# The LoRA correction of the gate tile moves from behind the up unit to behind its own gate unit, and Silu moves with it

## The diff under test

In three of the four tiles of each loop body (k = 2, 4, 6), the three gate LoRA matmuls stand behind the gate unit, ahead of the up unit, and increment a semaphore of their own; the three of up stay behind the up unit. The tile of k = 0, the first tile of a group and the last half tiles keep all of theirs together. Silu of the three tiles is taken on that semaphore during the up unit, where it stood behind the up unit's LoRA, ahead of the rounding of the next factors. The product with up now waits for up's LoRA by itself. PE waits for the split factors ahead of the gate's LoRA, thus one unit earlier.

```diff
@@ ScalarE, pairs
                         if k == 0:
                             begin_piece(g * NPIECE + i, 256)
+                        elif k % 2 == 0:
+                            act.wait_ge(gate_lora_done, g * 15 + i * 3 + k // 2)
+                            silu_pair(g * FT + (i * 4 + (1 + k // 2)), 1 + k // 2)
                         if k % 2 == 1:
                             q = i * 4 + (1 + k // 2)
                             paired(q)
                             if late:
                                 round_b(g * LN_B + q + 1, 2 * P)
-                                silu_pair(g * FT + q, 1 + k // 2)
+                            if k == 1:
+                                silu_pair(g * FT + q, 1)
+                            if late:
                                 round_unit(8 + at * 8 + k, half + (i - at) * 4)
                             else:
-                                silu_pair(g * FT + q, 1 + k // 2)
                                 round_b(g * LN_B + q + 1, 2 * P)
                             round_act(g * FT + q, 1 + k // 2, act_hi[:, bass.ds(q, 1), :])
@@ VectorE, product
                 dve.wait_ge(silu_done, q + 1)
+                dve.wait_ge(lora_done, q + 1)
@@ TensorE, ffn
-                        if k % 2 == 0:
+                        if k == 0:
+                            up(base + i * 8, 5, 1)
+                            lora_pair(1, g * LN_B + q)
+                        elif k % 2 == 0:
                             up(base + i * 8, 5 + k, 1 + k // 2)
-                            lora_pair(1 + k // 2, g * LN_B + q)
+                            lora(up_ps[(1 + k // 2) % 2], b_stack[:, :, P:2 * P], t_gu[:, 1, :, :]).then_inc(lora_done, 1)
                         else:
                             gate(base + i * 8, 5 + k, g * FT + q + 1, 2 + k // 2)
+                            if k < 7:
+                                pe.wait_ge(b_split, g * LN_B + q + 3)
+                                lora(gate_ps[k // 2 % 2], b_stack[:, :, 0:P], t_gu[:, 0, :, :]).then_inc(gate_lora_done, 1)
```

More of the change, by code:

```diff
@@ L197, in build @@
         unit_done, x_used, delta_done = sem("unit_done"), sem("x_used"), sem("delta_done")
-        lora_done = sem("lora_done")
+        lora_done, gate_lora_done = sem("lora_done"), sem("gate_lora_done")
         q_step, weff_stored, piece_stored = sem("q_step"), sem("weff_stored"), sem("piece_stored")
```

## The program it belongs to

```python
def lora_add(base, inp, A, B):
    Ab = A[layer_idx][lora_indices]
    Bb = B[layer_idx][lora_indices]
    t = jnp.einsum('bri,bni->bnr', Ab, inp)
    return base + jnp.einsum('bor,bnr->bno', Bb, t) * SCALE
gate = lora_add(jnp.einsum('bnh,fh->bnf', x, W_gate), x, A_gate, B_gate)
up = lora_add(jnp.einsum('bnh,fh->bnf', x, W_up), x, A_up, B_up)
act = jax.nn.silu(gate) * up
down = lora_add(jnp.einsum('bnf,hf->bnh', act, W_down), act, A_down, B_down)
...
x = x + down          # first layer
x = x + x @ w_eff.T   # second layer; w_eff is a 32-code quantization of its weight, plus a LoRA delta
```

## Baseline

| | kernel before |
|---|---|
| time, median of 3 | 1748.78 us |
| profiled execution: its time / its span | 1746.01 us / 1744.4 us |
| TensorE (PE) busy | 1730.3 us, 99% |
| VectorE (DVE) busy | 1445.7 us, 83% |
| ScalarE (ACT) busy | 646.2 us, 37% |
| chain that ended last | PE 93%, SPq 2%, DVE 2%, DMA 2% |
| granted TensorE clock | 1.0 of full speed |

### Its profile

One profiled execution on the slowest core, in us unless ns is written; L12 is line 12 of the kernel. 1 busy time (PEld: TensorE's weight loads), 2 busy tenths in 40 slices (PEclk: granted clock), 3 DMA queues, 4 the chain that ended last, 5 costly groups with the idle time before them and its releaser, 6 DMA issues.

```text
span 1744.4 us, 28011 instructions
## 1 busy us (share of the span) xinstructions
PE 1730.3 (99%) x7997; PEld 1443.9 (83%) x7997; DVE 1445.7 (83%) x2958; ACT 646.2 (37%) x911; POOL 160.9 (9%) x298
## 2 busy tenths in 40 slices
PE   8999999999999999999999999999999999999999
PEld 6788888888888888888888888888888888888887
DVE  7798897988988888987988888888988888886553
ACT  6343344224433334225333343234333343222331
POOL 6010101011000001011001010101000010000000
PEclk9999999999999999999999999999999999999999
DMA  6766545555555545455565545455544545445553
GB/s 196 215 192 189 171 139 172 164 162 154 175 177 168 176 133 180 154 169 154 174 183 167 161 140 189 159 164 158 166 138 147 150 143 180 152 139 185 193 194 101
DMA packets 176223, 288.72 MB, mean 166 GB/s; under 512 B 21994, under 2 KB 121466, under 8 KB 174826
## 3 DMA queue, kind: packets, MB, share of 16 engines
q1 hardware_dynamic: 163578, 256.58, 46.2%
q0 software_dynamic: 12576, 31.46, 7.4%
HBM read 266.39 MB, written 43.84 MB: 178 GB/s over the span
## 4 chain that ended last, share of the span: by engine, by line
PE 93%; SPq 2%; DVE 2%; DMA 2%; issue 1%; ACT 0%; DVEq 0%; ACTq 0%
PE gate_ps L1338 8%; PE gate_ps L1339 8%; PE gate_ps L1340 8%; PE up_ps L1338 8%; PE up_ps L1340 8%; PE up_ps L1339 8%; PE t_wide L1338 6%; PE t_wide L1339 6%; PE t_wide L1340 6%; PE out_ps L1338 6%; PE out_ps L1339 6%; PE out_ps L1340 6%; PE gate_ps L1368 2%; PE up_ps L1368 2%; DMA w_raw<-w_in 1%
## 5 line engine op out<-in xcount | busy, mean ns | idle before, releaser
L657 ACT ACTIVATE w_hi<-w_raw 128x1024 fp32r<-128x1024 f32 x320 | 340.8, 1066 | 769.6 <-DMA w_raw<-w_in 238.9
L925 DVE TENSOR_TENSOR w_lo<-w_raw,w_hi 128x1024 fp32r<-128x1024 f32 x298 | 364.4, 1223 | 142.8 <-ACT w_hi L657 138.7
L1045 DVE COPY_PREDICATED room<-q_mask,code_ps 128x256 f32<-128x256 uint8 (+1 forms) x840 | 362.7, 481 | 9.4 <-issue 4.7
L1338 PE MATMUL gate_ps<-x_both,w_hi 128*128 128x512 f32 (+1 forms) x704 | 274.1, 389 | 0.0
L1339 PE MATMUL gate_ps<-x_both,w_hi 128*128 128x512 f32 (+1 forms) x704 | 274.1, 389 | 0.0
L1039 DVE TENSOR_SCALAR q_mask<-room,thr 128x256 uint8<-128x256 f32 (+1 forms) x840 | 272.7, 366 | 0.7
L1340 PE MATMUL gate_ps<-x_both,w_lo 128*128 128x512 f32 (+1 forms) x704 | 273.2, 388 | 0.0
L1338 PE MATMUL up_ps<-x_both,w_hi 128*128 128x512 f32 x664 | 258.6, 390 | 0.8 <-DVE w_lo L925 0.8
L1340 PE MATMUL up_ps<-x_both,w_lo 128*128 128x512 f32 x664 | 258.4, 389 | 0.0
L1339 PE MATMUL up_ps<-x_both,w_hi 128*128 128x512 f32 x664 | 258.3, 389 | 0.0
L1340 PEld LDWEIGHTS gate_ps<-x_both,w_lo 128*128 128x128 f32 x704 | 132.2, 188 | 27.9
(11 more groups left out here) (194 smaller groups left out, 2357.0 us busy)
## 6 DMA issues: line engine op xcount, KB each, us to landing
w_raw<-w_in SPq DMA_DIRECT2D x267, 512.0 KB, 3.9
b_raw<-bgu_gathered SPq DMA_DIRECT2D x172, 96.0 KB, 2.0
b_raw<-bgu_gathered SPq DMA_DIRECT2D x258, 64.0 KB, 2.1
w_raw<-weff_scratch SPq DMA_DIRECT2D x32, 512.0 KB, 4.3
bgu_gathered<-bgu_in SPq DMA_DIRECT2D x24, 352.0 KB
x_scratch<-x POOLq DMA_DIRECT2D x32, 256.0 KB, 3.5
out<-x SPq DMA_DIRECT2D x31, 256.0 KB, 2.1
ad_gathered<-ad_in SPq DMA_DIRECT2D x32, 192.0 KB
```

The source lines that it names most:

```text
L657: return nc.scalar.activation(dst, src, ACT.Copy)
L925: done = nc.vector.tensor_tensor(by_tile(w_lo, c % SLOTS), raw_by_tile(c, last), f32(by_tile(w_hi, c % SLOTS)), ALU.subtract)
L1045: add(lambda: nc.vector.copy_predicated(target, q_mask[:, 2 * (i % 3) + chain, 0:width], code_of.to_broadcast([P, width])), after=0, befor ...
L1338: mm(out_ap, w_hi_ap, m_hi, start=start, stop=False)
```

## Forecast, written ahead of the run

The prediction took TensorE to bound the kernel: 0 for the matmuls, nothing from Silu, 0 to +2 us for last-body stalls, less what some of the 5.4 us of waits may give back. It forecast 1749.0 us, range 1746.3 to 1752.5.

## On the chip

Run time went up by 1.7%.

The changed kernel takes 1778.67 us (median of 4, 1770.1 to 1783.01) against 1747.97 us, the median of 4 executions of the kernel before: a ratio of 1.017 with a 95% interval of 1.0152 to 1.0188, 1.7% or about 30 us slower. The profiled execution is the quickest of the four: 1770.1 us, span 1768.5 us, 24.1 us over the span before.

The account below looks back on a forecast made before the run.

Parts of the forecast that it names:

- no difference: Whole kernel: the case of a time within 0.2% of before; chance 0.83.
- TensorE bounds the kernel, and only its waits can move the end: Whole kernel: PE busy 1730.3 of 1744.4 us, so only the number of matmuls or a PE wait moves the end.
- the matmuls cost the same when the block of six is split into three and three: LoRA matmuls on PE: gate's three take 0.35 us, up's three 0.36 us, the same apart; sum 0.
- the new place of Silu gains nothing: ScalarE behind the pair: about half a microsecond freed, but ScalarE is 37% busy and PE never waits for Silu; no gain.
- an ordinary tile has 1.8 us to spare, only the last body has none: Split factors: ready at 235.4, gate unit ends near 237.2; in the last body ready at 260.3, unit ends near 260.4.
- the last body: Behind the down LoRA's A factors: nothing to spare, a stall of 0 to 0.5 us in each of four groups, at most 2.
- the four waits of 5.4 us already in the trace: PE's waits for LoRA factors: claimed to be where the change makes the factors come no earlier, or only by little.
- The slow side named in the prediction: 60 moved blocks at about 0.1 us each, from shape changes or late factors: 6 us, so 1755 us; slower chance 0.11.

## Looking back

### Why the prediction was wrong

The forecast was 1749.0 us, range 1746.3 to 1752.5, with 0.83 on no difference. The kernel took 1778.67 us, 1.7% slower (1.0152 to 1.0188).

**The main cause.** TensorE now asks for a tile's split LoRA factors right behind the gate unit, one unit (5.45 us) earlier than before, and at the starts of the groups and in their last bodies they aren't there. In the profiled execution it waited 19.5 us for them instead of 5.4. Its clock fell to the 1.2 GHz level for some microseconds behind three of the stalls; its mean was 0.995 instead of 1.000, worth at most (1 - 0.995) x 1768.5 = 8.8 us, of which some 6 us lie behind the stalls. Waits and clock are up to 22.9 of the 24.1 us of this execution. The other three took 8 to 13 us longer still, at mean clocks of 0.991 to 0.993; by the same formula that explains 4 to 7 us of it, and they have no trace that shows the rest.

Two runs show it from both sides (beside them the kernel before took 1747.12 us): the kernel before with nothing but the early waits added took 1766.23 us, and the changed matmul order with the gate's LoRA 4.8 us later, behind the seventh of eight steps of up, took 1748.13 us, the time of before. The other 10 us or so come with one wait that the change adds to VectorE for each tile, and only where the need is early: the changed matmul order with the old place of Silu took 1777.14 us with that wait and 1766.73 us without it, while the run with the late need has the wait and lost nothing.

**Right: TensorE bounds the kernel, and only its waits can move the end.** In each of six changed kernels the growth of its waits and the loss of clock add up to what the profiled span gained, to within 2.7 us.

**Right: the matmuls cost the same when the block of six is split into three and three.** The run with as many splits and a late need measured a ratio of 0.9999 (0.9988 to 1.001), and with an early need and without VectorE's added wait the new order took 1766.73 us, as the early waits alone did (1766.23 us).

**Right: the new place of Silu gains nothing.** With Silu back behind up's LoRA the changed kernel took 1777.14 us (1774.02 to 1779.88), and with it moved 1778.67 us (1770.1 to 1783.01).

**Wrong: the step "an ordinary tile has 1.8 us to spare, only the last body has none".** It was read from two places of group 0, at 231 and 255 us, far from the start of a group; both are in its last body. In the trace of before the factors of the 60 moved tiles are ready 3.2 us behind the LoRA block in 21 places, where 5.45 us are to be had, but later than 5.45 us in 21 others. Those of a group's third tile come 12.8 us behind the block in group 0 and 7.8, 8.7 and 7.6 us in the others; ScalarE stands there for weight transfers (4.8 us in group 0 after) before it comes to the factors. These four places gave stalls of 6.08, 2.41, 1.70 and 1.50 us, 11.7 us together, where 4.1 us had been waited before, so 7.6 us more. The prediction gave them nothing. The late places right behind them gave no stall of their own in this execution, as a stall also puts off every need that follows it.

**Wrong: the four waits of 5.4 us already in the trace were taken as having no bearing.** Two of them, 1.74 and 2.35 us at 53 and 67 us, are the LoRA of the third and fourth tile waiting for these very factors. They said that even a unit later there was less than nothing to spare.

**Mis-sized: the last body.** It was named, at 0 to 0.5 us for each group. It measured 0, 2.69, 2.76 and 1.25 us. The prediction read this place in group 0 alone, where the factors are ready 5.4 us behind the LoRA block. In the same trace they are ready 7.2 us behind the block at that place in group 1 (641.75 + 0.36 to 648.65 + 0.69), 6.7 us in group 2 and 5.5 us in group 3, so 1.8 and 1.2 us too late were there to be read. Groups 1 to 3 also have a pause of VectorE in the last body, 1.3 to 1.8 us without a recorded releaser, which group 0 lacks; a transfer of the instruction queue begins with each. The added wait in the product, one instruction per tile that the prediction left out, let that pause fall ahead of the split of the factors. Without it the two large stalls were 0.91 and 0.26 us and the kernel with the new matmul order and the old Silu took 1766.73 us instead of 1777.14; how much of these 10 us is the pause and how much the spread of the stall at the very start is open.

**Missing: what a stall does to the clock.** The sum had no term for it. By the mean clock it was at most 8.8 us in the profiled execution, of which some 6 us lie behind the stalls, and at most 14.2 us in that of the kernel with Silu put back, where the waits themselves grew by 20.8 us. That TensorE's clock drops when the engine idles is also what the Trainium skill states ("TensorE: Matmul & The Clock Gate", "What's actually happening"), and the trace agrees: granted 0.50 from 52 to 56 us, after the engine had stood idle from 47.5 us on; it started again at 53.5 us.

The slow side named in the prediction put 6 us on the 60 moved blocks, for changes of shape or for factors late at many tiles. The changes of shape cost nothing. Late factors were the right kind of end, and they were late at many tiles, but seven stalls of 1.3 to 6.1 us gave the loss and not 0.1 us at each block.

### What to carry to other kernels

Before moving a consumer forward, list for every instance, and at least for the first and the last of each loop, when its input is ready and when it would be asked for; a typical instance says nothing, as the stalls are made by the untypical ones. Here such a list, from the trace of before, would have given about 14 us by an estimate: at the start and the end of each group the lateness beyond 5.45 us (7.3, 2.4, 3.2 and 2.2 us for the third tile; 1.8 and 1.2 us in the last bodies of groups 1 and 2), less the 4.1 us already waited. The waits grew by 14.1 us; that the sums agree so well is in part luck, as single places are off by up to 1.6 us. A wait that is already in the trace for that input, however small, says that the slack is already below zero there. Where TensorE hardly stood idle before, allow a second cost for the clock behind new stalls of some microseconds; by the mean clock it was at most half to two thirds of the stalls' growth in the five kernels with an early need.

### What the runs showed of the hardware

- Not every stall lowers the clock. Of like lengths in the changed kernel, the stall of 2.69 us at 659 us was followed by half clock and that of 2.76 us at 1053 us was not (below, windows of the kernel after); nor was that of 2.35 us in the kernel before. What decides it these runs don't show. The times of the changed kernel spread over 13 us in 4 executions, those of before over 3 us in 4 and over 8 us in 13 others.

```profile
658.00:661.00 3.00, 0.92 (x5) 1.00 0.00 0
661.00:664.00 3.00, 2.39 (x9) 0.72 0.26 75
664.00:667.00 3.00, 3.00 (x11) 0.71 0.70 201
...
1052.00:1056.00 4.00, 1.24 (x6) 1.00 0.00 0
1056.00:1060.00 4.00, 4.00 (x20) 1.00 0.45 118
```

- VectorE paused 1.3 to 1.8 us in the last body of groups 1 to 3, which stands as code of its own behind a loop, in all seven kernels and with no semaphore behind it. One added wait per tile moved the pause to another instruction. A packet of the instruction queue began within 0.4 us of the start of each of these 21 pauses, so it looks as if VectorE waited for its code, which no run took apart. Each trace has a few more pauses without a releaser elsewhere, up to 3.1 us long, and not all of them have such a packet (none at 1454 to 1456 us of the kernel before).
